# Two transformer layers conditioned by scale and shift: how the modulation rows are formed, and the order of work at four boundaries

**Profiler page.** How to read it: one execution, slowest core, us unless ns; L and a number is a source line. 1 busy time by engine, 2 the same in 40 slices (tenths; PEclk the granted TensorE clock), 3 DMA queues, 4 the chain that set the end, 5 groups by cost and what they waited for, 6 DMA issues and landing times.

```text
span 484.0 us, 6161 instructions; the slowest of 8 cores (479.2 to 484.0 us)
## 1 busy us (share of the span) xinstructions
PE 446.7 (92%) x2267; PEld 297.6 (61%) x2267; DVE 277.0 (57%) x359; ACT 200.2 (41%) x328; POOL 119.6 (25%) x119
## 2 busy tenths in 40 slices
PE   2879999999997999999999897989999789999996
PEld 0657663333465888888758674434336468888874
DVE  1267846757565954633545768786765266514225
ACT  1361135567526533423274234565673464102000
POOL 4230005113222500200137689642422100000000
PEclk9979999999999999999989989799999999999999
DMA  7778912536306193142052052366432624300002
GB/s 207 240 223 230 207 54 65 131 80 186 130 17 246 27 283 132 40 171 87 1 195 88 1 130 52 82 146 203 91 93 84 180 82 149 111 1 0 1 0 87
DMA packets 30806, 54.86 MB, mean 113 GB/s; under 512 B 3685, under 2 KB 4965, under 8 KB 30778
## 3 DMA queue, kind: packets, MB, share of 16 engines
q1 hardware_dynamic: 29770, 54.40, 39.5%
q10 hardware_dynamic: 1008, 0.08, 0.2%
HBM read 40.71 MB, written 1.05 MB: 86 GB/s over the span
## 4 chain that ended last, share of the span: by engine, by line
PE 67%; issue 14%; DVE 7%; ACT 4%; POOL 4%; POOLq 3%; DVEq 1%; ACTq 0%
PE psum L618 9%; PE psum L619 9%; PE psum L620 8%; PE psum L780 6%; PE psum L770 5%; PE psum L788 5%; PE psum L752 4%; DVE row_max L1119 3%; PE psum L644 3%; PE psum L646 3%; PE psum L645 3%; POOL sinv L1184 2%; PE psum L690 2%; PE psum L803 2%; PE psum L804 2%
## 5 line engine op out<-in xcount | busy, mean ns | idle before, releaser
L1119 DVE TENSOR_REDUCE row_max<-psum 128x2 f32<-128x1024 f32 x64 | 75.0, 1216 | 19.5 <-PE psum L752 19.5
L963 ACT ACTIVATE probs<-psum 128x512 f32<-128x512 f32 x128 | 66.1, 605 | 38.7 <-PE psum L770 38.7
L618 PE MATMUL psum<-h_high,w_high 128*128 128x512 f32 (+1 forms) x176 | 69.8, 397 | 3.0 <-DVE h_low L1095 3.0
L619 PE MATMUL psum<-h_low,w_high 128*128 128x512 f32 (+1 forms) x176 | 68.7, 390 | 0.0
L620 PE MATMUL psum<-h_high,w_low 128*128 128x512 f32 (+1 forms) x176 | 68.7, 390 | 0.0
L644 PE MATMUL psum<-stacks,qk 128*128 128x512 f32 (+1 forms) x108 | 42.4, 392 | 0.2 <-DVE stacks L476 0.2
L646 PE MATMUL psum<-stacks,qk 128*128 128x512 f32 (+1 forms) x108 | 42.1, 389 | 0.0
L645 PE MATMUL psum<-stacks,qk 128*128 128x512 f32 (+1 forms) x108 | 42.1, 389 | 0.0
L618 PEld LDWEIGHTS psum<-h_high,w_high 128*128 128x128 f32 (+1 forms) x176 | 32.7, 186 | 12.9 <-issue 4.0
L770 PE MATMUL psum<-stacks 98*128 98x512 f32 x128 | 40.2, 433 | 0.3 <-DVE row_max L1119 0.2
L770 PEld LDWEIGHTS psum<-stacks 98*128 98x128 f32 x128 | 22.1, 192 | 24.9 <-issue 14.8
(11 more groups left out here) (141 smaller groups left out, 737.9 us busy)
## 6 DMA issues: line engine op xcount, KB each, us to landing
raw<-in_mod SPq DMA_DIRECT2D x12, 1024.0 KB, 5.2
stacks<-qk SPq DMA_DIRECT2D x96, 128.0 KB, 2.4
raw<-in_a SPq DMA_DIRECT2D x6, 1024.0 KB, 6.7
raw<-in_down SPq DMA_DIRECT2D x6, 1024.0 KB, 6.5
raw<-in_qk SPq DMA_DIRECT2D x3, 1024.0 KB, 11.1
raw<-in_v SPq DMA_DIRECT2D x2, 1024.0 KB, 6.9
raw<-in_proj SPq DMA_DIRECT2D x2, 1024.0 KB, 7.9
raw<-in_g SPq DMA_DIRECT2D x2, 1024.0 KB, 5.2
```

The source lines that it names most:

```text
L618: pe.matmul(target, sh, mh, start=(i == 0), stop=False)
L619: pe.matmul(target, sh, ml, start=False, stop=False)
L963: act.activation(probs[:, kt % 2, h, :], bank[b], ACT.Exp, scale=SCALE).then_inc(*exped.post((l, g, kt, h)))
L1119: dve.tensor_reduce(row_max[:, g % 2, heads, qt], psum[:, b:b + 2, :], AX.X, ALU.max).then_inc(*max_read.post((l, g, qt, pair)))
```

**Old kernel.**

| what | before |
|---|---|
| median time | 487.49 us (486.54 to 527.0, 3 runs) |
| profiled execution | 486.05 us, span of its slowest core 484.0 us |
| spans of the 8 cores | 479.2 to 484.0 us |
| TensorE (PE) busy | 446.7 us, 92% of the span |
| VectorE (DVE) busy | 277.0 us, 57% |
| ScalarE (ACT) busy | 200.2 us, 41% |
| GpSimd (POOL) busy | 119.6 us, 25% |
| mean granted TensorE clock, core 0 | 0.978 |

**Task.**

```python
# layer 0
mod = silu(c) @ w_ada + b_ada
shift_msa, scale_msa, gate_msa, shift_mlp, scale_mlp, gate_mlp = split(mod, 6)
h = layernorm(x) * (1 + scale_msa) + shift_msa
x = x + gate_msa * (attention(h @ w_qkv, 16 heads) @ w_proj + b_proj)
h2 = layernorm(x) * (1 + scale_mlp) + shift_mlp
x = x + gate_mlp * (gelu(h2 @ w_fc1 + b_fc1) @ w_fc2 + b_fc2)
# layer 1: the same plan with mod = c @ ada_w.T + ada_b, rmsnorm with weights, q and k
# normalised per head and rotated by 3D positions, and silu(h2 @ w1.T) * (h2 @ w3.T) as MLP
```

**Change tried.**

- The condition is stored in one column of a zeroed matrix of 33 columns, so that a shift product fills row 0 and a scale product row 1 of each 32-row quarter of one PSUM bank. Both accumulate into the same bank, and share one copy and one pick with two columns.
- At the three later boundaries the order of updates, statistics, applies, row products, copies, picks and transposes is another, and some `occupy` steps go.
- At the start the tokens are loaded ahead of the weights; the first scale weights come in two column halves, each with its own product, copy and pick. Three of the four chunks are modulated on ScalarE instead of two.
- The first product after each modulation begins on the high part of a chunk and waits for the low part only ahead of the matmul that reads it.

```diff
+BY_DVE = ((3,), (2, 3), (2, 3), (2, 3))
+HALVED = ("mod", 0, SCALE_MSA)
...
-        rows = [("mod_rows", l, j, b + i) for i, j in enumerate((shift, scale, gate_of))]
-        copies = [("mod_copy", *r[1:]) for r in rows]
-        outs = [("mod_out", l, shift, b + 3), ("mod_out", l, scale, b), ("mod_out", l, gate_of, b + 1)]
+        rows = [("mod_rows", l, shift, b), ("mod_rows", l, scale, b), ("mod_rows", l, gate_of, b + 2)]
+        copies = [("mod_copy", l, scale, b), ("mod_copy", l, gate_of, b + 2)]
+        outs = [("mod_out", l, scale, b + 1), ("mod_out", l, gate_of, b + 3)]
         if stage == 1:
 
             s = [product[0], update[0], product[1], stats[0], update[1], product[2], apply[0], stats[1], update[2], turn[0],
-                 product[3], apply[1], stats[2], turn[1], rows[0], rows[1], update[3], stats[3], apply[2], copies[0], turn[2],
-                 outs[0], copies[1], rows[2], outs[1], copies[2], ("occupy", 2, b + 2), apply[3], turn[3], outs[2],
-                 ("occupy", 3, b)]
+                 product[3], apply[1], stats[2], rows[0], rows[1], update[3], turn[1], apply[2], stats[3]]
         else:
-            s = [*product, update[0], stats[0], update[1], stats[1], update[2], apply[0], copies[0], turn[0], rows[0], rows[1],
-                 stats[2], update[3], apply[1], turn[1], outs[0], copies[1], apply[2], stats[3], turn[2], outs[1], rows[2],
-                 copies[2], apply[3], turn[3], outs[2], ("occupy", 3, b + 2)]
+            s = [*product, update[0], stats[0], update[1], stats[1], apply[0], update[2], stats[2], turn[0], rows[0], rows[1],
+                 update[3], apply[1], stats[3], turn[1]]
+            if stage == 0:
+                s += [copies[0], apply[2]]
+        s += [copies[0]] * (stage > 0) + [rows[2], outs[0]] + [apply[2]] * (stage == 2)
+        s += [turn[2], apply[3], copies[1], turn[3], outs[1], ("occupy", 3, b)]
...
-    s += [("mod_rows", 0, SHIFT_MSA, 4), ("mod_copy", 0, SHIFT_MSA, 4)] + [("apply", 0, t) for t in range(TT)]
-    s += [("occupy", 6, 7), ("turn", 0, 0), ("chunk", FIRST, 0, "dve"), ("chunk", FIRST, 1, "dve"),
-          ("mod_out", 0, SHIFT_MSA, 6), ("turn", 0, 1), ("occupy", 2, 7), ("turn", 0, 2), ("turn", 0, 3), ("occupy", 2, 7),
-          ("mod_rows", 0, SCALE_MSA, 5), ("mod_copy", 0, SCALE_MSA, 5), ("mod_out", 0, SCALE_MSA, 7),
-          ("chunk", FIRST, 2, "act"), ("chunk", FIRST, 3, "act"), ("split", FIRST, "chunks"), ("occupy", 9, 4)]
-    s += [("whole", 0)] + [("modulate", 0, c) for c in range(DC)]
+    s += [("apply", 0, t) for t in range(TT)] + [("turn", 0, 0), ("turn", 0, 1)]
+    s += [("half_rows", 0, SHIFT_MSA, 0, 4), ("half_rows", 0, SHIFT_MSA, 1, 5), ("turn", 0, 2), ("turn", 0, 3), ("occupy", 12, 7),
+          ("half_rows", 0, SCALE_MSA, 0, 4), ("half_copy", 0, SCALE_MSA, 0, 4), ("occupy", 3, 7),
+          ("high", FIRST, 0, "dve"), ("low", FIRST, 0),
+          ("half_out", 0, SCALE_MSA, 0, 7), ("half_rows", 0, SCALE_MSA, 1, 5), ("half_copy", 0, SCALE_MSA, 1, 5),
+          ("high", FIRST, 1, "dve"), ("low", FIRST, 1), ("occupy", 4, 4),
+          ("half_out", 0, SCALE_MSA, 1, 6), ("high", FIRST, 2, "act"), ("occupy", 9, 4), ("whole", 0),
+          ("modulate", 0, 0), ("high", FIRST, 3, "act"), ("low", FIRST, 2), ("low", FIRST, 3), ("split", FIRST, "chunks")]
+    s += [("modulate", 0, c) for c in range(1, DC)]
...
-            s += [("load", PIECES[0]), step] + [("load", p) for p in PIECES[1:RAW]]
+            s += [step] + [("load", p) for p in PIECES[:RAW]]
...
-        cond_wide = sb("cond_wide", [P, 2, DC, HD])
+        cond_wide, pick_two = sb("cond_wide", [P, 2, DC, HD + 1]), sb("pick_two", [P, 2])
...
+        def condition(l, j, c):
+
+            return cond_wide[:, l, c, 0:HD] if j in SCALES else cond_wide[:, l, c, 1:HD + 1]
...
+                    if p == HALVED:
+                        for k in range(2):
+                            columns = slice(k * n // 2, (k + 1) * n // 2)
+                            sp.dma_start(raw[:, i % RAW, :].rearrange("p (c n) -> p c n", c=c)[:, :, columns],
+                                         src[:, :, columns]).then_inc(*half_in[k].post(p))
...
+                    last = (sl, mh) if stage in (None, 2) else (sh, ml)
                     if stage is not None:
 
+                        pe.wait_ge(*modulated.at((stage, i)))
+                    pe.matmul(target, sh, mh, start=(i == 0), stop=False)
+                    pe.matmul(target, *((sh, ml) if stage in (None, 2) else (sl, mh)), start=False, stop=False)
+                    if stage is not None:
                         pe.wait_ge(*h_ready.at((stage, i)))
-                    pe.matmul(target, sh, mh, start=(i == 0), stop=False)
-                    pe.matmul(target, sh, ml, start=False, stop=False)
-                    mm = pe.matmul(target, sl, mh, start=False, stop=(i == len(terms) - 1))
+                    mm = pe.matmul(target, *last, start=False, stop=(i == len(terms) - 1))
...
                 for c in range(DC):
-                    pe.wait_ge(*h_ready.at((0, c)))
+                    terms = [operands[i](c) for i in range(2)]
+                    pe.wait_ge(*high_split["dve" if c < 2 else "act"].at((p, c)))
+                    pe.wait_ge(*modulated.at((0, c)))
+                    for i in range(2):
+                        pe.matmul(targets[i], terms[i][0], terms[i][2], start=(c == 0), stop=False)
                     pe.wait_ge(*low_split["dve"].at(p if c == DC - 1 else (p, c)))
                     for i in range(2):
-                        sh, sl, mh, ml = operands[i](c)
-                        pe.matmul(targets[i], sh, mh, start=(c == 0), stop=False)
-                        pe.matmul(targets[i], sh, ml, start=False, stop=False)
-                        mm = pe.matmul(targets[i], sl, mh, start=False, stop=(c == DC - 1))
+                        pe.matmul(targets[i], terms[i][1], terms[i][2], start=False, stop=False)
+                    pe.wait_ge(*h_ready.at((0, c)))
+                    for i in range(2):
+                        mm = pe.matmul(targets[i], terms[i][0], terms[i][3], start=False, stop=(c == DC - 1))
                         if c == DC - 1:
                             mm.then_inc(*qk_filled.post((0, 0, i)))
...
-                    banks.claim(pe, b, mod_copied, (l, j))
+                    if j not in SCALES:
+                        banks.claim(pe, b, mod_copied, (l, j + 1 if j in SHIFTS else j))
                     w = raw[:, raw_slot(p), :].rearrange("p (c n) -> p c n", c=DC)
                     for c in range(DC):
-                        mm = pe.matmul(bank[b][HD * c:HD * (c + 1), :], cond_wide[:, l, c, :], w[:, c, :],
+                        mm = pe.matmul(bank[b][HD * c:HD * (c + 1), :], condition(l, j, c), w[:, c, :],
+                                       start=j not in SCALES, stop=j not in SHIFTS)
+                    mm.then_inc(*mod_filled.post((l, j)))
...
+                elif kind == "half_rows":
+                    l, j, k, b = step[1:]
+                    if j in SHIFTS:
+                        pe.wait_ge(*cond_ready.at(l))
+                        pe.wait_ge(*raw_in[raw_slot(("mod", l, j))].at(("mod", l, j)))
+                        banks.claim(pe, b, mod_copied, (l, j + 1) if k else (l, j + 1, k))
+                    else:
+                        pe.wait_ge(*half_in[k].at(("mod", l, j)))
+                    w = raw[:, raw_slot(("mod", l, j)), :].rearrange("p (c n) -> p c n", c=DC)
+                    for c in range(DC):
+                        mm = pe.matmul(bank[b][HD * c:HD * (c + 1), 0:D // 2], condition(l, j, c),
+                                       w[:, c, k * D // 2:(k + 1) * D // 2], start=j in SHIFTS, stop=j in SCALES)
+                    mm.then_inc(*mod_filled.post((l, j) if k else (l, j, k)))
+                elif kind == "half_out":
+                    l, j, k, b = step[1:]
+                    pe.wait_ge(*mod_copied.at((l, j) if k else (l, j, k)))
+                    banks.claim(pe, b, mod_done, (l, j) if k else (l, j, k))
+                    if k == 0:
+                        pe.wait_ge(*two_ready.at("pick_two"))
+                    for c in range(2 * k, 2 * k + 2):
+                        mm = pe.matmul(bank[b][:, 2 * c:2 * c + 2], row_of(l, j)[:, c * P:(c + 1) * P], pick_two[:],
                                        start=True, stop=True)
-                    mm.then_inc(*mod_filled.post((l, j)))
+                    mm.then_inc(*mod_picked.post((l, j) if k else (l, j, k)))
...
                     if j in MODT:
+                        if (l, j) == (0, SCALE_MSA):
+                            pe.wait_ge(*two_ready.at("pick_two"))
                         for c in range(DC):
-                            mm = pe.matmul(bank[b][:, c:c + 1], row_of(l, j)[:, c * P:(c + 1) * P], pick[:, 0:1],
+                            mm = pe.matmul(bank[b][:, 2 * c:2 * c + 2], row_of(l, j)[:, c * P:(c + 1) * P], pick_two[:],
```

(100 more changed lines are left out.)

**Outcome.** The kernel now needs 2.3% less time.

The changed kernel takes 475.29 us (median of 4 runs, 474.47 to 476.39). Against the kernel before (486.54 and 487.49 us; two further runs, of 521.96 and 527.0 us, are left out) the ratio is 0.9771, 95% interval 0.9746 to 0.9796: about 11 us less, faster by 2.3%. The experiments ran on three other chips, and on two of them TensorE was granted less of its clock (in the traces 0.81 for some 150 us, on some or all cores) in 25 of 26 executions of the changed kernel and its variants (unaltered it took 489.14, 491.09 and 494.13 us with that and 476.14 without, where 12 of 14 executions of the kernel before took 484.13 to 487.39 us), so whole times from these two chips are told and not compared, stages are compared on cores outside such a stretch, and whether the change brings this on there stays open.

The account below looks back on a forecast made before the run. TensorE was taken to idle or run small fillers at four places while ScalarE, VectorE and GpSimd chains finish. Gains of 6.5 + 2.8 + 2.9 + 4.0 = 16.2 us off 487.5 gave 471.3, forecast 472 us, range 466 to 479.

Parts of the forecast that it names:

- the sum behind it, 16.2 us: Whole kernel: gains of 6.5, 2.8, 2.9 and 4.0 us at four places, off 487.5 us, giving 471.3 us.
- the second layer's attention: Work between restarts: TensorE 90% busy or more there, so an earlier restart should reach the end almost whole; 0 us change.
- 2.9 us at the layer boundary: Between layers: last apply placed near 244.0 us, not 246.77; TensorE's transposes end about 2.2 us earlier, plus 0.7 us.
- the start, 6.5 us: Kernel start: tokens first and half the scale work bring the first product from 28.14 to about 21.5 us.
- the new limit: Kernel start: the first projection's weights, chunk 0 landing only at 17.51 us, bound the first product.
- the slow clock: Kernel start: after the first product at about 21.5 us, ScalarE and a slow clock set the pace.
- the two other boundaries: After the first and second attention: reordered work and no wait for the low part gain 2.8 and 4.0 us.
- the split wait: Three later boundaries: the first product no longer waits for the low part, worth 0.7 us each.
- The way to no gain: First weights land some 4 us later; half clock costs 5.7 us at each of three boundaries; about 492 us.

**Why the prediction was too large, and what holds of it.**

**The measured outcome.** The kernel is faster by 2.3% (475.29 us; ratio 0.9771, interval 0.9746 to 0.9796), since TensorE starts its work earlier at the kernel's start and at two of three later boundaries. In the mean of the cores the start gives 4.4 us, the boundary after the first attention 2.7 us (15.06 to 12.40) and that after the second 3.9 us (15.43 to 11.57). The work between is in the main carried through unchanged (81.7 us in the first layer's MLP and 92.0 in the rest of the second layer, before and after). The forecast was 472 us with a range of 466 to 479; the sum behind it, 16.2 us, was too large by 5.4 us on the slowest core, which gained 10.8 us (span 484.0 to 473.2). Of the 5.4 us, 2.3 are missing at the layer boundary, 2.3 in the second layer's attention and 0.5 at the start.

**The step that failed: 2.9 us at the layer boundary.** The forecast moved the last normalised tile forward there and let the first product follow. The tile did move: on most cores the transposes ended 8.7 us after the first of them instead of 10.9, by the 2.2 us forecast. But nothing was gained: the boundary took 17.07 us before and 17.24 after, in the mean. What the step left out is the wait that the earlier work runs into. GpSimd's memset of the ones rows, 3.51 us, starts with the end of the layer on either side, and VectorE's small operation on `modT` can't finish under it: it took 2.26 us, to 239.00 us, where the memset ends at 238.98. Before, the operation came 0.2 us before the memset's end and took 0.23 us, so no wait was to be seen, though it ended 0.02 us behind the memset then too. TensorE then idled for 2.34 us and ran its next matmuls at 0.63 us instead of 0.39, at half clock. With the memset put behind the boundary, alone, the operation took 0.17 us and the boundary 14.6 us: 2.5 us below the kernel before, near the 2.9 forecast. With fillers to keep TensorE busy instead, the wait stayed at 2.26 us and the boundary took 16.4 us: the clock is worth 0.8 us, the wait 1.9. In another execution of the changed kernel the clock stayed full on four of eight cores after the same idle time, and there too the boundary took 16.4 us.

The Trainium skill, page "SBUF — State Buffer", section "Who interferes with whom", says that a VectorE `tensor_scalar` in a mode that takes both ports and a GpSimd instruction block each other, whichever comes first holding the pair for its whole length. The trace agrees to 0.02 us, though no run shows the mode in which the operation ran. The same section says that a VectorE instruction with at most one SBUF input, outside these modes, isn't held up, and under the same memset the addition that reads PSUM and one SBUF tensor took 0.17 us.

**Left out: the second layer's attention.** The forecast took its 121.8 us as unchanged. On the slowest core it took 124.2, and 123.3 to 124.2 on four of eight; before, all eight took 121.7 to 121.9. What these four cores have more is a stretch at half clock: on cores 0 and 6 from about 309 to 316 us, on cores 5 and 7 from about 326 to 330 us. Windows of core 0 (the first two lines) and core 3 after the change (us, busy us of PE, PEld, DVE, ACT and POOL with their counts, granted clock, DMA share, GB/s):

```profile
303.40:313.40 10.00, 8.39 (x40) 3.96 (x40) 6.61 (x8) 5.12 (x11) 4.54 (x1) 0.78 0.58 130
313.40:323.40 10.00, 9.86 (x62) 4.08 (x65) 6.28 (x7) 5.60 (x12) 1.29 (x1) 0.88 0.49 135
...
302.00:312.00 10.00, 8.31 (x56) 4.06 (x56) 7.55 (x9) 6.14 (x12) 4.55 (x1) 1.00 0.49 112
312.00:322.00 10.00, 9.86 (x68) 4.08 (x61) 6.95 (x11) 5.79 (x12) 1.28 (x1) 1.00 0.55 155
```

Core 0 is granted 0.78 and 0.88 where core 3 is granted 1.00, and in the same busy time of TensorE it gets through fewer matmuls (40 against 56, then 62 against 68). It isn't the memset: with the memset late, two of four cores still took 123.3 and 124.0 us. Why the clock falls on some cores and not on others stays open: on cores 5 and 7 TensorE's idle times just ahead of the fall, 0.3 and 0.5 us, are those of core 3, where it does not fall.

**Mis-sized: the start, 6.5 us.** It was 6.0 us on the slowest core and 4.4 in the mean. The forecast took the first weights as the new limit and put the first product at 21.5 us. It ran at 23.8 us on core 0 and at 22.9 in the mean (21.6 to 23.8). On core 0 the limit was not the weights, which landed at 18.11 us against 17.51 before, but the twelve fillers ahead of the first scale half: they took 2.71 us and ended only at 19.1 us. ScalarE then came to split the third weight chunk at 21.69 us, not near 20, and modulated at 22.21. On core 3, where the fillers took 1.47 us, the half began at 16.9 and the first product at 21.6 us. On three cores (2, 5 and 7) ScalarE did wait for the weights there, by 0.2 to 1.3 us. A kernel without these fillers was not run. That the slowest core still came near 6.5 us is luck in part: the slow clock that the forecast counted behind the first product didn't come. Before, the granted clock was half around the first product on all eight cores (on core 0 from 25.6 to 32.4 us), after the change on none. So 3.2 of the 4.4 us are the earlier first product, and 1.2 lie behind it.

Of the gain, the order of the loads, the halved scale weights and the steps and chunks that go with them make only 1 to 2 us: with the old start alone put back the kernel took 477.92 us, and the stages behind began that much later in the mean of the cores. With the old waits in the first two products alone it took 476.85 us and they began about 1 us later, as the first product came 1 us later, on three of eight cores with half clock behind it. The rest is left to the shared bank, copy and pick, which no run puts back alone.

**Right: the two other boundaries.** 2.8 and 4.0 us were forecast, 2.7 and 3.9 measured, and in the way forecast: on core 0 the last transposes came 2.1 us earlier at the first (forecast 2.1) and ended 3.4 us earlier at the second (forecast 3.3). The part put down to the split wait, 0.7 us each, is right for the first product, but only 0.5 us of it remain when that product is finished, as a run with the old waits of these boundaries showed. The order, with the shared bank, copy and pick, makes the other 2.2 and 3.4 us.

**The way to no gain** that the forecast named, the first weights some 4 us later and half clock behind each restart, showed only in part. The first weights landed 1.1 us later in the mean of the cores (18.5 us against 17.4). The clock fell at one of three boundaries, and cost 0.8 us there in place of 5.7.

**What to carry to other kernels.**

Ahead of moving work forward, look at what runs on the engines beside it at its new place: an operation hidden by a slow chain, such as the 3.5 us memset on GpSimd here, may hold up VectorE once the chain is shorter. A product that can begin on the high part should not wait for the low part: the wait cost the first product 0.7 us at the boundaries here, and at the start, behind 1.84 us of idle time, eight matmuls at half clock as well. Read a gain at each restart on all cores, for the slowest core of one trace mixes the arrival of its loads and its clock into it.

**What the hardware showed that was not expected.**

- A VectorE operation on 4 elements per partition waited 2.1 us for a GpSimd memset that only writes two partitions (2.26 us against 0.17), while one that reads PSUM ran through it in 0.17 us.
- After the same idle time of TensorE, 2.34 us, the granted clock fell to half on all eight cores in one execution of the changed kernel and on four of eight in another.
- On the same program and chip the cores' first product at the start lay between 24.4 and 28.5 us before the change, and between 21.6 and 23.8 after.
- The same stage of attention took 121.6 to 124.2 us on the eight cores of one execution, by the granted clock, with equal work.
